# Another order of slots in a software-pipelined attention on one core

### Which function is being tuned?

```python
# layer 0, 8 batches of 256 tokens, 16 heads of 8; layer 1, the same per expert (4) with its own weights
Q = (jnp.einsum('bld,ed->ble', q, Wq) + bq)...   # K from k, V from v in the same way
scores = jnp.einsum('bhqd,bhkd->bhqk', Q, K) * scale
scores = jnp.where(mask[:, None, None, :], -jnp.inf, scores)
attn = jax.nn.softmax(scores, axis=-1)
out = jnp.einsum('bhqk,bhkd->bhqd', attn, V)
return jnp.einsum('bld,ed->ble', out, Wo) + bo
```

### Which lines change?

In PE's list the transpose of the maxima moves from slot 0 to slot 1; the transpose of the output from behind the scores of slot 3 to the head of slot 4; the output product from behind the scores of slot 4 to ahead of those of slot 5; the value products of slot 4 go between the two halves of its scores; and the query projection moves from slot 6 to the head of slot 7, with the key projection after the value products of slot 7. DVE and ACT take the matching places.

```diff
--- before.py
+++ after.py
@@
     sem = lambda n: t.sem(f"{nm}_{n}")
-    proj_qk, qk_out = sem("proj_qk"), sem("qk_out")
+    proj_q, proj_k, q_out, k_out = sem("proj_q"), sem("proj_k"), sem("q_out"), sem("k_out")
     split_1, split_r, split_2, split_3 = (sem(f"split_{n}") for n in "1r23")
     stacked = [sem(f"stacked{j}") for j in range(NBUF)]
     proj_v, v_out = sem("proj_v"), sem("v_out")
@@
                 def transpose_max():
                     wait_units(pe, max_red, HALVES, u + 2)
-                    wait_units(pe, qk_out, 2, clip(u + 4))
+                    wait_units(pe, k_out, 1, clip(u + 4))
                     if isinstance(u, int):
                         wait_units(pe, v_out, 1, clip(u + 3))
                         wait_units(pe, combined, COMB, clip(u - 1))
@@
                     wait_units(pe, av_out, 1, u)
                     wait_units(pe, max_parts, 2, clip(u + 2))
                     if isinstance(u, int):
+                        wait_units(pe, k_out, 1, clip(u + 4))
                         wait_units(pe, combined, COMB, clip(u - 1))
                     for k in range(KT):
                         for half in range(2):
@@
                     wait_units(pe, combined, COMB, clip(u))
                     if isinstance(u, int):
                         wait_units(pe, max_parts, 2, clip(u + 2))
-                        wait_units(pe, qk_out, 2, u + 4)
+                        wait_units(pe, k_out, 1, u + 4)
                     src = cfg.src_kv(u + 3)
                     for k in range(KT):
                         mm = pe.matmul(t.ps_pj[:, k * D:(k + 1) * D], src[:, k * P:(k + 1) * P], t.wv[:, w, :],
                                        start=True, stop=True)
                     mm.then_inc(proj_v, 1)
-                def project_qk():
+                def project_q():
                     w = cfg.weight(u + 4, j)
                     wait_units(pe, v_out, 1, u + 4)
                     if not cfg.static_batches and j == 0:
                         wait_group(pe, xb_in, u + 4)
-                    pe.matmul(pj_q, t.wq[:, w, :], cfg.src_q(u + 4), start=True, stop=True)
-                    pe.matmul(pj_k, t.wk[:, w, :], cfg.src_kv(u + 4), start=True, stop=True).then_inc(proj_qk, 1)
+                    pe.matmul(pj_q, t.wq[:, w, :], cfg.src_q(u + 4), start=True, stop=True).then_inc(proj_q, 1)
+
+                def project_k():
+                    w = cfg.weight(u + 4, j)
+                    wait_units(pe, q_out, 1, u + 5)
+                    pe.matmul(pj_k, t.wk[:, w, :], cfg.src_kv(u + 4), start=True, stop=True).then_inc(proj_k, 1)
                 def by_key(s, hl):
@@
                     if s == SLOTS // 2 and isinstance(u, int) and u == -3:
                         cfg.extra.tensor(pe)
-                    for n in range(GRP):
-                        if unit_valid(u):
-                            by_key(s, n)
-                        if unit_valid(u + 2):
-                            by_query(2 * s + n // 2, n % 2)
-                    if s == 0 and unit_valid(u + 1):
+                    def score_pairs(pairs):
+                        for n in pairs:
+                            if unit_valid(u):
+                                by_key(s, n)
+                            if unit_valid(u + 2):
+                                by_query(2 * s + n // 2, n % 2)
+
+                    def values():
+                        if s == 0:
+                            if unit_valid(u - 1):
+                                times_v(SLOTS - 1, u - 1, (j - 1) % NBUF)
+                        elif unit_valid(u):
+                            times_v(s - 1, u, j)
+
+                    if s == 4:
+                        if unit_valid(u - 1):
+                            transpose_o()
+                        score_pairs((0, 1))
+                        values()
+                        score_pairs((2, 3))
+                        continue
+                    if s == 5 and unit_valid(u - 1):
+                        project_y()
+                    if s == 7 and unit_valid(u + 4):
+                        project_q()
+                    score_pairs(range(GRP))
+                    if s == 1 and unit_valid(u + 1):
                         transpose_max()
                     if s == 2 and unit_valid(u - 1):
                         transpose_av()
-                    if s == 3 and unit_valid(u - 1):
-                        transpose_o()
-                    if s == 4 and unit_valid(u - 1):
-                        project_y()
                     if s == 5 and unit_valid(u + 3):
                         project_v()
-                    if s == 6 and unit_valid(u + 4):
-                        project_qk()
-                    if s == 0:
-                        if unit_valid(u - 1):
-                            times_v(SLOTS - 1, u - 1, (j - 1) % NBUF)
-                    elif unit_valid(u):
-                        times_v(s - 1, u, j)
+                    values()
+                    if s == 7 and unit_valid(u + 4):
+                        project_k()
             steps(pe, step)
@@
                     else:
                         src = t.xnT[:, ds((u + 4).group(0) * S + 0, S)]
                     wait_units(act, proj_v, 1, u + 4)
+                    wait_units(act, proj_k, 1, u + 4)
                     act.activation(t.xb[:, :], src, ACT.Copy).then_inc(xb_in, 1)
-                def copy_qk():
+                def copy_q():
                     w = cfg.weight(u + 4, j)
-                    wait_units(act, proj_qk, 1, u + 5)
+                    wait_units(act, proj_q, 1, u + 5)
                     wait_units(act, split_3, 1, clip(u + 3))
                     act.activation(t.qk32[:, j % 2, 0, :], pj_q, ACT.Identity, bias=t.bq[:, w:w + 1],
-                                   scale=cfg.q_scale).then_inc(qk_out, 1)
-                    act.activation(t.qk32[:, j % 2, 1, :], pj_k, ACT.Identity,
-                                   bias=t.bk[:, w:w + 1]).then_inc(qk_out, 1)
+                                   scale=cfg.q_scale).then_inc(q_out, 1)
+
+                def copy_k():
+                    w = cfg.weight(u + 3, j3)
+                    wait_units(act, proj_k, 1, u + 4)
+                    wait_units(act, split_3, 1, clip(u + 2))
+                    act.activation(t.qk32[:, j3 % 2, 1, :], pj_k, ACT.Identity,
+                                   bias=t.bk[:, w:w + 1]).then_inc(k_out, 1)
                 for s in range(SLOTS):
                     if s == SLOTS // 2 and isinstance(u, int) and u == -3:
                         cfg.extra.scalar(act)
                     if s == 1 and unit_valid(u - 1):
                         copy_av(u - 1)
+                    if s == 0 and unit_valid(u + 3):
+                        copy_k()
                     if s == 4 and unit_valid(u - 1):
                         copy_oT()
-                    if s == 6 and unit_valid(u + 3):
-                        copy_v()
-                    if s == 6 and not cfg.static_batches and j == 0 and unit_valid(u + 4):
-                        copy_batch()
                     if s == 7 and unit_valid(u + 4):
-                        copy_qk()
+                        copy_q()
                     if unit_valid(u):
                         wait_units(act, score, SLOTS, u, s + 1)
                         wait_units(act, av, SLOTS, u, s - 3)
                         act.activation(t.prob[:, s % 4, :], t.ps_sc[:, s % 2, :], ACT.Exp).then_inc(prob, 1)
+                    if s == 5 and not cfg.static_batches and j == 0 and unit_valid(u + 4):
+                        copy_batch()
+                    if s == 5 and unit_valid(u + 3):
+                        copy_v()
             steps(act, step)
@@
                 for s in range(SLOTS):
                     if s == SLOTS // 2 and isinstance(u, int) and u == -3:
                         cfg.extra.vector(v)
-                    if s == 1 and unit_valid(u + 1):
+                    if s == 2 and unit_valid(u + 1):
                         split_max()
                     if s == 3 and unit_valid(u - 1):
                         normalise()
-                    if s == 5 and unit_valid(u - 1):
-                        combine()
                     if unit_valid(u + 2):
                         reduce_half(2 * s)
                         reduce_half(2 * s + 1)
+                    if s == 4 and unit_valid(u - 1):
+                        combine()
             steps(v, step)
@@
                 src = t.qk32[:, j % 2, :, :]
                 part = lambda n: t.part[:, j % 2, n, :, :]
                 zeros = t.zero[:, :].unsqueeze(2).to_broadcast([P, 2, S])
-                wait_units(pool, qk_out, 2, u + 5)
+                wait_units(pool, q_out, 1, u + 5)
+                wait_units(pool, k_out, 1, u + 5)
                 if unit_valid(u + 2):
                     wait_buf(pool, stacked, DMA_IN, u + 2, (j + 2) % NBUF)
```

### What did one profiled run look like?

How to read it: one execution, slowest core, us unless ns; L and a number is a source line. 1 busy time by engine, 2 the same in 40 slices (tenths; PEclk the granted TensorE clock), 3 DMA queues, 4 the chain that set the end, 5 groups by cost and what they waited for, 6 DMA issues and landing times.

```text
span 937.0 us, 20279 instructions
## 1 busy us (share of the span) xinstructions
PE 732.2 (78%) x7105; PEld 369.4 (39%) x7105; DVE 681.1 (73%) x1414; ACT 513.1 (55%) x646; POOL 229.1 (24%) x218
## 2 busy tenths in 40 slices
PE   3599999675046106883699999999999999999997
PEld 3234444232044004662234444444444444444443
DVE  7678885368977063886578888888888888888861
ACT  3216777426504022443227777777777677777675
POOL 3323310000004000334332232232233233233200
PEclk9559999878568557995559999999999999999998
DMA  6122210000003892000212221211212222222200
GB/s 176 37 67 68 56 54 3 1 0 0 0 1 43 92 116 32 4 2 0 67 52 56 71 60 53 75 53 55 72 53 60 66 55 60 64 61 56 71 3 6
DMA packets 82267, 44.98 MB, mean 48 GB/s; under 512 B 11432, under 2 KB 79592, under 8 KB 82218
## 3 DMA queue, kind: packets, MB, share of 16 engines
q1 hardware_dynamic: 82218, 44.33, 20.6%
HBM read 4.30 MB, written 1.25 MB: 6 GB/s over the span
## 4 chain that ended last, share of the span: by engine, by line
PE 36%; DVE 8%; issue 5%; ACT 2%; SPq 1%; DVEq 0%; DMA 0%; POOL 0%; ACTq 0%
PE ps_av L833 12%; PE ps_sc L802 8%; DVE row_max L936 6%; PE ps_mx L817 3%; PE ps_pj L769 3%; PE ps_pj L790 2%; PE ps_pj L781 2%; ACT attn_av L875 2%; PE ps_pj L791 2%; PE ps_pj L761 1%; DVE attn_o L956 1%; PE ps_pj L770 1%; DVE rden L954 1%; SPq L1027 1%; PE ps_pj L754 1%
## 5 line engine op out<-in xcount | busy, mean ns | idle before, releaser
L936 DVE TENSOR_REDUCE row_max<-ps_mx 128x2 f32<-128x512 f32 x640 | 407.6, 682 | 86.6 <-PE ps_mx L817 82.0
L924 ACT ACTIVATE prob<-ps_sc 128x1024 f32<-128x1024 f32 x320 | 327.8, 1024 | 150.0 <-PE ps_sc L802 148.5
L817 PE MATMUL ps_mx<-region 62*128 62x256 bf16 x1280 | 227.0, 288 | 13.4 <-DVE row_max L936 10.9
L833 PE MATMUL ps_av<-prob,v_aug 128*32 128x256 f32 x2560 | 205.4, 392 | 11.5 <-ACT attn_av L875 10.1
L802 PE MATMUL ps_sc<-region 64*128 64x256 bf16 x1280 | 205.3, 274 | 0.0
L802 PEld LDWEIGHTS ps_sc<-region 64*128 64x128 bf16 x1280 | 96.2, 94 | 137.4 <-issue 100.1
L1008 POOL TENSOR_TENSOR unit_work<-unit_work,zero_col 128x512 bf16<-128x512 f32 x40 | 41.6, 1040 | 371.3 <-ACT unit_work L905 371.3
L817 PEld LDWEIGHTS ps_mx<-region 62*128 62x128 bf16 x1280 | 86.9, 96 | 60.3 <-DVE row_max L936 44.5
L833 PEld LDWEIGHTS ps_av<-prob,v_aug 128*32 128x32 f32 x2560 | 51.4, 108 | 70.9 <-issue 48.6
L1704 DVE TENSOR_TENSOR prob<-ps_mx,region 128x384 f32<-128x384 f32 x64 | 33.8, 551 | 28.3 <-PE ps_mx L1588 20.8
L1010 POOL TENSOR_TENSOR unit_work<-unit_work 128x512 f32<-128x512 f32 x40 | 47.3, 1182 | 3.1
(11 more groups left out here) (254 smaller groups left out, 973.8 us busy)
## 6 DMA issues: line engine op xcount, KB each, us to landing
region<-unit_work SPq DMA_DIRECT2D x480, 64.0 KB
region<-unit_work SPq DMA_DIRECT2D x12, 512.0 KB, 13.8
region<-max_split SPq DMA_DIRECT2D x80, 8.0 KB
out<-x_normed SPq DMA_DIRECT2D x8, 128.0 KB, 1.9
region<-ctx_tok_T SPq DMA_DIRECT2D x24, 8.0 KB
prob<-in_L_ffn_wq SPq DMA_DIRECT2D x1, 256.0 KB, 3.1
prob<-in_L_ffn_wk SPq DMA_DIRECT2D x1, 256.0 KB, 3.8
wv_T<-in_L_ffn_wv SPq DMA_DIRECT2D x1, 256.0 KB, 4.2
```

The costliest lines, as they stand in the source:

```text
L817: mm = pe.matmul(t.ps_mx[:, half % 2, hl * S:(hl + 1) * S], t.qs[low:low + MAX_ROW, columns(j2, at + qt * P, P)], t.ks[low:low + MAX_ROW, ...
L833: mm = pe.matmul(t.ps_av[hl * QUAD:(hl + 1) * QUAD, g // 2 * S:(g // 2 + 1) * S], v_aug, t.prob[:, s % 4, hl * S:(hl + 1) * S], start=(odd ...
L924: act.activation(t.prob[:, s % 4, :], t.ps_sc[:, s % 2, :], ACT.Exp).then_inc(prob, 1)
L936: v.tensor_reduce(t.mx[:, j % 2, o, 2 * pair:2 * pair + 2, qt], t.ps_mx[:, half % 2, :].rearrange("p (h k) -> p h k", h=2), AX_X, ALU.max) ...
```

### What were the times without the change?

| what | value |
|---|---|
| median of 3 | 938.01 us (936.81 to 938.02) |
| profiled execution: its time, and its span | 938.78 us, 937.0 us |
| PE busy, share of the span | 732.2 us (78%) |
| DVE busy | 681.1 us (73%) |
| ACT busy | 513.1 us (55%) |
| in 500 to 900 us (expert attention), of each 100 us: PE, DVE, ACT busy | about 96, 84, 72 us; granted PE clock 1.00 |
| in 220 to 450 us (feed-forward and mLSTM, not touched) | PE clock 0.60 to 0.72 |
| one unit of the expert attention | 14.00 us (the same reduction starts at 695.20 and 709.20 us) |
| one unit of the first attention | 14.00 us (the same addition starts at 120.09 and 134.09 us) |

### What happened to the run time?

Slower: a run takes 0.77% more time than it did.

The changed kernel takes 945.48 us (median of 4 runs, 942.85 to 946.56) against 938.01 us for the kernel before: a ratio of 1.0077, 95% interval 1.0054 to 1.0100. It is 0.8% slower, on the other side of what was forecast and outside the range.

The account below looks back on a forecast made before the run. PE sets the pace in both attentions. Units fall from 14.00 us to near 13.95, 13.8 in the first attention: 3 us less over 32 and 8 units, about 1 given back at the starts, so 936.0 us, range 926 to 943.

Parts of the forecast that it names:

- that gap and its size: Value projection waits for the bank the output product filled: a new gap of about 0.4 us a unit.
- the other gaps: Slot 0's 0.45 us returns at slot 1; about 0.3 us gained at sums' copy, about 0.15 before output's transpose and product.
- The change removes no work; it only moves waits: Premise for PE in both attentions: its work stays, only waits move; some 1.1 us of a 14.00 us unit are gaps.
- the units outside the loop: First attention's units near 13.8 us, with one 0.42 us addition; expert attention's near 13.95 us, against 14.00 before.
- the loop's units: Expert attention's units: near 13.95 us each instead of 14.00, including a new gap of about 0.4 us.
- The longer chain at each start: Query, copy, key at each attention's start gives back about 1 us of the 3 us gained in the units.
- The other side: Slower (chance 0.22): value projection's gap 0.6 us or more delays DVE and ACT, 0.2 us per unit, 36 units, 944 us.

### Why was the prediction wrong?

The prediction took the 14.00 us unit apart, moved each gap to where the new order puts it, and summed to 13.95 us in the expert attention and 13.8 in the first, 936.0 us in all. Measured were a mean of 14.21 us in the loop of the expert attention and 13.96 behind it, 13.77 us in the first, and 945.48 us.

**Main cause of the measured outcome.** The output product now stands directly ahead of the scores of slot 5, and the value projection behind them needs the PSUM bank which that product filled. VectorE has added the product to its accumulator, and the projection can start, only 0.98 us after those scores began, and they fill 0.54 us; so TensorE idles 0.43 us a unit in the loop of the expert attention, 0.54 us in two units of four. Groups of matmuls that are pulled apart add 0.31 us. The two together exceed the 0.61 us of older waits that the new order takes away. With nothing but the value projection moved behind the value products of that slot, the kernel takes 937.88 us instead of 945.48. With nothing but the output product moved in the kernel before, it takes 950.33 us instead of 937.78.

**Right: that gap and its size.** The prediction gave it about 0.4 us, from the distance between the last output matmul and the end of the addition.

**Right: the other gaps, nearly.** It said that the 0.45 us which TensorE lost at slot 0 would return at slot 1: 0.44 us. It said that about 0.3 us before the value products that wait for the copied sums would vanish, and about 0.15 us before the output's transpose and product: all are gone, and they had been 0.34 and 0.19 us. The gaps of a shorter unit of the loop fell from 1.10 to 0.92 us, by 0.18 where the forecast had 0.05.

**Wrong: "The change removes no work; it only moves waits".** This is the step that failed, and with it the side. It adds work to TensorE, because groups that are pulled apart cost more than together. The query and key projections took 1.06 us as a pair and take 0.63 + 0.63 apart; the scores of slot 4 took 0.54 us whole and take 0.33 + 0.32 in halves. That is 0.31 us a unit, enough to turn 0.18 us of gaps gained into 0.13 us lost; the unit grew by 0.15 us. The trace of before had this: the key projection's weights were loaded from 707.45 us on, while the query matmuls ran, 0.22 us ahead of its own first matmul at 707.67, and the time from its start to the next group was 0.52 us, not the 0.63 of a projection that stands alone, whose load starts with its matmuls. The Trainium skill says in "TensorE: Matmul & The Clock Gate", section "Architectural detail: the array is 16× 32×32, not 1× 128×128", that TensorE's queue can pull a weight load ahead of matmuls in flight; this row agrees with that. For the halved scores the price is read from starts alone, and its cause is not shown. No run joins groups without moving a wait as well, so the price rests on those starts and on sums that close: 0.13 against 0.15 us for this unit.

**Luck: the units outside the loop.** In the first attention 13.8 us were forecast and 13.77 came, behind the loop 13.95 and 13.96. There errors cancel. The groups cost 0.31 us more than forecast. The new gap is 0.04 us instead of about 0.2 in the first attention and 0.23 instead of 0.4 behind the loop, because the addition starts 0.26 us after the last output matmul, where the forecast had 0.47 from a unit of the loop; and the old waits fell by about 0.1 us more than forecast.

**Splitting was still worth its price.** With the halves of slot 4 joined again the units of the loop grew by 0.15 us and the kernel took 947.30 us, with the two projections joined by 0.17 us and 946.81. The times alone are too near 945.48 to decide; the units do. The first split hides 0.26 us in which TensorE would wait for VectorE's reductions, for 0.11 us; the second 0.35 us of waits for the reductions and for the copied sums, for 0.20. So the price explains most of the error of the forecast, and the bank's wait is what could be taken away.

**Too small: the loop's units.** The forecast held 0.4 us for the gap in all of them. In two of four it is 0.54 us, since there the addition starts 0.58 instead of 0.47 us after the last matmul. The kernel before had the same late start, but hid it.

**Too small: the starts and the range.** The longer chain at each start was put at about 1 us for both; the two starts took 1.1 and 0.7 us longer, and the first attention as a whole 155.9 us instead of 155.5. The other side was named as a gap of 0.6 us or more before the value projection that makes VectorE and ScalarE late, 0.2 us a unit, 944 us. Its 0.2 us a unit and its time came near, but not by its mechanism: the gap was 0.54 us at most, the gaps of a unit fell all the same, and the rest was the price of pulling groups apart, which the range, ending at 943, left out. Of the 7.5 us that the kernel lost, 1.7 stay open: the trace of after shows 5.8 us lost within the attentions.

One rule of the chip stands behind the wait: the Trainium skill, "PSUM — Partial Sum Buffer", section "PSUM bank collisions raise a hardware error", asks to guard by bank and quadrant and not by address, so that other columns of the same bank would not free the projection from it. No run here tried that.

### What carries over to other kernels?

When work is reordered on the engine that sets the pace, sum two lists, not one: where each wait goes, and what each group costs from start to start with its new neighbours, since a weight load that ran under the group before can have to be paid once the two are apart, as with the two projections here (1.06 us together, 1.26 apart). Put between a producer and the next user of its buffer as much other work as the reader in between takes, counted from the producer's last instruction to the reader's end with its start-up (here 1.08 us from the start of the last output matmul, of which the two additions are 0.61). A pass through one steady unit is not the whole sum: here the same addition started later in the loop (0.46 to 0.58 us) than in the units outside it (0.26), and the starts of the attentions cost 1.8 us more.

### What did the runs show of the hardware?

- Two VectorE additions whose rows are indexed by a loop register started 0.46 to 0.58 us after the last matmul they wait for; outside the loop, with constant indices, 0.26 us. The loop's units alternate by 0.12 us with it. That the index is the cause is not isolated.
- Two projections of 128x128 float32 weights over 256 columns take 1.06 us from start to start back to back, and 0.63 us each when they stand apart.
- Four pairs of score matmuls take 0.54 us in one piece and 0.65 us in two.
